# The last part's table comparison: one VectorE operation a column instead of one a piece

## The chip, the cores and the metric

One NeuronCore of a Trainium2 chip runs the whole program. The metric is the device time of one execution in microseconds; three executions of the kernel before took 2520.74, 2529.65 and 2549.91 us, so the median is 2529.65 us. Another execution was profiled, and all views below are of that one.

## What is computed

A graph layer on 12,500 nodes of 256 channels, and behind it a mixture-of-experts layer. Only the graph layer matters here, and of it the mean over edges:

```python
time_feat = relu(edge_attr @ W_time.T + b_time)          # 212,500 edges, 64 channels
sums   = segment_sum(time_feat, src, num_segments=n)     # by node
counts = segment_sum(ones, src, num_segments=n)
node_time_feat = sums / maximum(counts, 1.0)[:, None]
combined = concatenate([node_feat, node_time_feat], axis=-1)
fused = relu(combined @ W_fusion.T + b_fusion)
out   = x + fused @ W_up.T + b_up
```

The rest (layer norms, a shared MLP, four experts with a top-2 gate) follows on all nodes.

## The kernel before

**Two halves.** The first walks over the edges in 208 steps of 1024 edges, in four parts of 52 steps. TensorE makes the edge features, ScalarE cuts each into three bf16 pieces (high, middle, low), and TensorE moves the rows so that those of one bucket of 256 nodes stand together. GpSimd scatters them into a table in HBM, one table a part (`tables[k]`). The second half of the program (from `mean` on) works on the nodes, 25 groups of four tiles.

**Reading a table.** A part's table is read back in 80 loads. `load_table` on SyncE (lines 512 to 525) brings 441 KB a load into one of four buffers `tab` (NTB = 4). A load holds three chunks (CL = 3) of 128 rows of three blocks (BLOCK = 3), so nine columns (TC = 9) a load, and each column carries, beside its features, the low number of its node (0 to 255) in bf16, at `LO`, twice in a row. VectorE compares that number with a row of 0 to 255 (`iota_lo`): the result is a one-hot of 256 columns for each of the nine columns. `hot_piece` (lines 1074 to 1077) does it for one chunk, three columns, in one TENSOR_TENSOR of 768 elements a partition, into one of two buffers `hot`, one in the arena and one in the weights (`w_all`). TensorE multiplies the one-hots with the table's rows (`add_up`, line 676, 54 matmuls a load) into one of two PSUM banks, and VectorE adds the bank's three sums to `sums` at a column that it reads into a register (`add_chunk`, line 1097; `fetch_column`, line 1080).

**The order of the work.** Each engine runs a program written by hand. VectorE's unit is a turn (`turn(k, n)`): for each of three chunks it adds the chunk of load n-1, compares the chunk of load n+1, and fetches the next column. A turn's first add waits until TensorE has multiplied load n-1; its first comparison waits for load n+1 to land; TensorE multiplies load n meanwhile, once the adds of load n-2 are made (`s_added`) and its one-hots stand (`s_hot`). SyncE issues load t when TensorE is done with load t-4 (`s_sum_ps`, line 515).

The first three parts' turns are spread over the steps of the next part. The last part has no next part: its 80 loads run by themselves (`last_turns`), with no other work on VectorE and TensorE and none on ScalarE and GpSimd, and only then does the node half begin. In this document "the last part" is that stretch, from the first load's issue at 1735.9 us to the last add at 1920.3 us.

Of the kernel before, what the change touches and what calls it, by code (L numbers as in the profile page):

```python
# [11 lines left out]
BLOCK = 3  # L12
NODES_A_BUCKET = 256
# [13 lines left out]
def gnn_ffn(nc, x, src_e, src_g, attr, weights, dims, out):  # L27
    f32r, f16, u16 = mybir.dt.float32r, mybir.dt.float16, mybir.dt.uint16
    f32, bf16, i32 = mybir.dt.float32, mybir.dt.bfloat16, mybir.dt.int32
# [26 lines left out]
    CH, CL, CR = 128, 3, 1  # L56
# [30 lines left out]
    with ExitStack() as ctx:  # L87
# [3 lines left out]
        def sem(name):  # L91
            return ctx.enter_context(nc.semaphore(name))


        NATTR, NPAY, NROWS, NDEST, NTB, NSLOT, NXA, NIB = 3, 3, 9, 4, 4, 3, 3, 4
        s_w, s_src, s_src_g, s_src_rest, s_zero_ends, s_ends_up = sem("s_w"), sem("s_src"), sem("s_src_g"), sem("s_src_rest"), sem("s_zero_ends"), sem("s_ends_up")
        s_attr = [sem(f"s_attr{i}") for i in range(NATTR)]
        s_scatter = [sem(f"s_scatter{i}") for i in range(NROWS)]
# [12 lines left out]
        s_z, s_high, s_less_high, s_mid, s_less_mid, s_low, s_lo = (sem(f"s_{n}") for n in ("z", "high", "less_high", "mid", "less_mid", "low", "lo"))  # L111
        s_slot, s_begun, s_dest_ps, s_dest, s_moved, s_rows = (sem(f"s_{n}") for n in ("slot", "begun", "dest_ps", "dest", "moved", "rows"))
        s_b3, s_w1 = sem("s_b3"), sem("s_w1")
        s_hot, s_sum_ps, s_added = sem("s_hot"), sem("s_sum_ps"), sem("s_added")

        s_stat_a, s_mv_a, s_sd_a, s_rs_a = sem("s_stat_a"), sem("s_mv_a"), sem("s_sd_a"), sem("s_rs_a")
        s_xn_a, s_xs_a, s_xt_ps, s_xt_a = sem("s_xn_a"), sem("s_xs_a"), sem("s_xt_ps"), sem("s_xt_a")
# [72 lines left out]
        def carve(shape, dt, partitions=P):  # L190
            free = int(np.prod(shape))
            words = free if dt in (f32, i32) else (free + 1) // 2
            a = arena[0:partitions, top[0]:top[0] + words]
            top[0] += words
            assert top[0] <= ARENA, top[0]
            if dt != f32:
                a = a.bitcast(dt)[:, 0:free]
            if len(shape) == 1:
                return a
            names = "abcd"[:len(shape)]  # L200
            return a.rearrange(f"p ({' '.join(names)}) -> p {' '.join(names)}",
                               **dict(zip(names[1:], shape[1:])))
# [41 lines left out]
        dest = [carve([GS], i32) for _ in range(NDEST)]  # L244
        row_buf = [carve([BLOCK, PW], bf16) for _ in range(NROWS)]
        iota_lo = carve([NODES_A_BUCKET], bf16)
        shared_from = top[0]
        tab = [carve([CL, CR, ROW], bf16) for _ in range(NTB)]
        hot = [carve([TC, NODES_A_BUCKET], bf16), w_all[:, w1_at:w1_at + TC * NODES_A_BUCKET // 2].bitcast(bf16).rearrange("p (t c) -> p t c", c=NODES_A_BUCKET)]
# [85 lines left out]
        def pairs(a, n):  # L335
            return a.rearrange("p (c u) -> p c u", u=2).unsqueeze(1).to_broadcast([P, n, a.shape[1] // 2, 2])

        def each_pair(a, n):
            return a.unsqueeze(2).to_broadcast([P, a.shape[1], n // 2, 2])

        def in_pairs(a):
            return a.rearrange("p t (c u) -> p t c u", u=2)
# [159 lines left out]
        def sync_program(e):  # L502
            e.dma_start(src_i, src_e).then_inc(s_src, 16)
            e.dma_start(w_all[:], weights).then_inc(s_w, 16)

            def load_attr(n):
                if n >= NATTR:
                    e.wait_ge(s_z, n - NATTR + 1)
                e.dma_start(attr_in[n % NATTR][0:ONES_AT], attr[:, n, :, :]).then_inc(s_attr[n % NATTR], 16)

            row_reg = e.alloc_register("row")

            def load_table(k, n):
                t = sum_first[k] + n
                if n == 0:
                    e.wait_ge(s_size, size_no(k, "load_rows"))
                if t >= NTB:
                    e.wait_ge(s_sum_ps, CL * (t - NTB + 1))
                if n == 0:
                    for g in range(parts[k][1] * GS - NROWS, parts[k][1] * GS):  # L520
                        e.wait_ge(s_scatter[g % NROWS], scattered(g))
                    e.wait_ge(s_zero_ends, 16 * N_ZERO_WRITES * (k + 1))
                e.reg_load(row_reg, load_rows[0:1, t:t + 1])
                row = e.snap(row_reg, min_val=0, max_val=(loads[k] - 1) * CL * CH)
                e.dma_start(tab[t % NTB], tables[k][bass.ds(row, CL * CH), :].rearrange("(c p r) w -> p c r w", p=P, r=CR)).then_inc(s_table[t % NTB], 16)

            for n in range(NATTR):
                load_attr(n)
            for step in range(n_steps):
                if step and step + NATTR - 1 < NS:  # L530
                    load_attr(step + NATTR - 1)
                for a, name in node_at.get(step, []):
                    if name == "load":
                        if a >= NXA:
                            e.wait_ge(s_xs_a, a - NXA + 1)
                        else:
                            e.wait_ge(s_keys, 2 + NSORTS)
                        n = rows[a // TN][a % TN]
                        e.dma_start(xa[a % NXA][0:n, :], x[a * P:a * P + n, :]).then_inc(s_x[a % NXA], 16)
                for k, n in turn_at.get(step, []):  # L540
                    for m in turn_loads(k, n):
                        load_table(k, m)
                if step in ends_up_at:
                    k = ends_up_at[step]
                    e.wait_ge(s_size, size_no(k, "zero_idx"))
                    e.dma_start(zero_idx[k][ZERO_ROWS:2 * ZERO_ROWS, NSMALL:N_ZERO_WRITES], zero_idx[k][0:ZERO_ROWS, N_ZERO_WRITES:NZ]).then_inc(s_ends_up, 16)
                for a, name in node_at.get(step, []):
                    g, t = a // TN, a % TN
                    if name == "keep_x":
                        e.wait_ge(s_xs_a, a + 1)  # L550
                        e.dma_start(x_ln[g * P:(g + 1) * P, t * D:(t + 1) * D], xs_a).then_inc(s_xln[a % 2], 16)
                    if name == "store":
                        j = a // 2
                        e.wait_ge(s_fused_a, j + 1)
                        row = g * P + t // 2 * A
                        for i in range(2):
                            e.dma_start(fused_dram[row:row + A, i * P:(i + 1) * P], fused_a[j % 2][i * A:(i + 1) * A]).then_inc(s_fused_out[j % 2], 16)
            for k, n in last_turns:
                for m in turn_loads(k, n):
                    load_table(k, m)  # L560

            def load_xs(g):
                if g >= 2:
                    e.wait_ge(s_x1, landed_x1(g - 2))
                e.dma_start(xs[g % 2][:, 0:nt[g], :].rearrange("p t d -> p (t d)"), x_ln[g * P:(g + 1) * P, 0:nt[g] * D]).then_inc(s_xln_in[g % 2], 16)
                if g >= 2:
                    e.wait_ge(s_pre, g - 1)
                e.dma_start(fused_in[g % 2][0:nt[g] * A // 2], fused_dram[g * P:g * P + nt[g] * A // 2, :]).then_inc(s_fused_in[g % 2], 16)

            def landed_x1(g):  # L570
                return 2 * (g + 1)

            e.wait_ge(s_added, N_LOADS * CL)
            for a in range(NT - 2, NT):
                e.wait_ge(s_xln[a % 2], 16 * (a // 2 + 1))
            for j in range(NT // 2 - 2, NT // 2):
                e.wait_ge(s_fused_out[j % 2], 32 * (j // 2 + 1))
            load_xs(0)
            for i in range(NG + 1):
                if i + 1 < NG:  # L580
                    load_xs(i + 1)
                if i:
                    g = i - 1
                    full, r0 = full_tiles(g), g * TN * P
                    e.wait_ge(s_o, g + 1)
                    if full:
                        e.dma_start(out[r0:r0 + full * P, :].rearrange("(t p) d -> p t d", p=P), o[g % 2][:, 0:full, :]).then_inc(s_out[g % 2], 16)
                    if full < nt[g]:
                        e.dma_start(out[r0 + full * P:N, :], o[g % 2][0:rows[g][-1], full, :]).then_inc(s_out[g % 2], 16)
            for g in range(max(0, NG - 2), NG):  # L590
                e.wait_ge(s_out[g % 2], landed(g, x_dmas))
# [270 lines left out]
        def vector_program(e):  # L862
# [211 lines left out]
            def hot_piece(k, n, c):  # L1074
                t = sum_first[k] + n
                lo_of = tab[t % NTB].rearrange("p c r (h w) -> p (c r h) w", h=BLOCK)[:, c * PIECE:(c + 1) * PIECE, LO:LO + 2]
                e.tensor_tensor(in_pairs(hot[t % 2][:, c * PIECE:(c + 1) * PIECE]), pairs(iota_lo, PIECE), each_pair(lo_of, NODES_A_BUCKET), ALU.is_equal).then_inc(s_hot, 1)  # L1077

            def fetch_column(t, c):
                e.reg_load(regs[c], offs[0:1, t * CL + c:t * CL + c + 1])  # L1080
# [353 lines left out]
        def scalar_program(e):  # L1434
# [41 lines left out]
            for step in range(n_steps):  # L1476
# [53 lines left out]
                if moving:  # L1530
                    keep_rows(GS * (s - 1) + 3)

            def relu(g, name, out_sb, bias):
                u = hid_no(g, name)
                e.wait_ge(s_hid_ps, u)
                e.activation(out_sb[:, 0:nt[g] * P], bank[BH[(u - 1) % 2]][:, 0:nt[g] * P], ACT.Relu, bias=bias).then_inc(s_hid, 1)  # L1536
# [225 lines left out]
```

## Time and profile before

| | |
|---|---|
| median of three runs | 2529.65 us (2520.74 to 2549.91) |
| profiled execution | 2522.36 us |
| its span, first to last instruction | 2520.6 us, so 1.8 us lie around it |
| mean granted TensorE clock | 0.956 of full speed |
| the last part | 1735.9 to 1920.3 us, 184.4 us for 80 loads |

PE is TensorE's matmul, PEld its weight load, DVE VectorE, ACT ScalarE, POOL GpSimd, SP SyncE; DVEq and SPq are what the sequencers of VectorE and SyncE do. A row of a table of groups ends with the busy time in us and the mean duration of one in ns, then the idle time of the engine just before them and what ended it. Two VectorE instructions overlap at their ends, so the distance from start to start is shorter than a duration.

### The profile page before, as it was taken

Reading aid. Unit: us, or ns where it says so; the run is one execution under the profiler, and the core shown is the slowest. Engines: PE = TensorE matmul, PEld = TensorE weight load, DVE = VectorE, ACT = ScalarE, POOL = GpSimd, SP = SyncE. Lnnn points to the kernel's source line nnn. Section 1 sums busy time; section 2 is a strip of 40 time slices with the busy share of each in tenths; the row PEclk is TensorE's granted clock in tenths of the full one; section 3 lists DMA queues with packets and bytes.
Section 4 is the critical chain, followed back from the end, with each engine's and each line's share of the span. In section 5 each row is a group of like instructions: output and inputs, shape, how many; then the busy total and the mean of one; then the engine's idle time right before and its main releaser. Section 6 shows DMA issues by size and latency. Waiting matters only on the chain.

```text
span 2520.6 us, 78834 instructions
## 1 busy us (share of the span) xinstructions
PE 2198.8 (87%) x29502; PEld 1811.0 (72%) x29502; DVE 1871.7 (74%) x5694; ACT 1332.8 (53%) x2860; POOL 1175.3 (47%) x940
## 2 busy tenths in 40 slices
PE   5788777798999888989988899897887999999998
PEld 2566565687888777878877888786885666666665
DVE  9876876788888777888856777666996667666665
ACT  2667677665666665666665666552001444444443
POOL 0667766665666666666665666663001111111110
PEclk7889899999999999999999999998998999999999
DMA  2333434566667566667656667665773111111111
GB/s 73 98 104 114 157 125 125 162 194 181 211 204 213 159 186 183 189 208 213 204 152 181 187 195 216 200 186 154 207 211 105 38 57 57 41 54 57 49 47 34
DMA packets 251783, 361.19 MB, mean 143 GB/s; under 512 B 35216, under 2 KB 225354, under 8 KB 250222
## 3 DMA queue, kind: packets, MB, share of 16 engines
q1 hardware_dynamic: 207972, 236.08, 34.2%
q0 software_dynamic: 43200, 119.22, 12.9%
q8 instruction: 238, 3.90, 0.7%
q14 instruction: 139, 1.14, 0.2%
q10 hardware_dynamic: 234, 0.85, 0.1%
HBM read 208.01 MB, written 197.15 MB: 161 GB/s over the span
## 4 chain that ended last, share of the span: by engine, by line
PE 68%; DVE 8%; ACT 8%; issue 7%; DMA 3%; another core or an unknown queue 3%; DVEq 1%; POOL 0%; SPq 0%; ACTq 0%; POOLq 0%
PE moved L647 17%; PE bank L676 16%; PE bank L763 8%; PE bank L633 7%; PE moved L776 6%; PE bank L651 4%; DMA arena<-table 2%; ACT arena L1436 2%; PE bank L660 2%; ACT arena L1442 2%; PE bank L803 2%; DVE arena L995 1%; ACT arena L1536 1%; DVE arena L1176 1%
## 5 line engine op out<-in xcount | busy, mean ns | idle before, releaser
L1641 POOL DMA_INDIRECT table<-arena x832 | 1046.7, 1258 | 630.8 <-ACT arena L1442 356.6
L1442 ACT ACTIVATE arena<-moved 128x588 bf16<-128x588 f32 x832 | 545.6, 661 | 270.3 <-PE moved L647 185.1
L647 PE MATMUL moved<-arena 128*128 128x196 bf16 x4992 | 617.6, 260 | 25.9 <-ACT arena L1442 13.8
L647 PEld LDWEIGHTS moved<-arena 128*128 128x128 f16 x4992 | 462.9, 100 | 119.3 <-issue 35.7
L1436 ACT ACTIVATE arena<-bank 128x512 f32<-128x512 f32 x624 | 372.3, 597 | 317.1 <-remote 127.0
L1097 DVE TENSOR_TENSOR sums<-sums,bank 128x130 f32 x960 | 274.2, 286 | 293.1 <-PE bank L676 178.0
L1176 DVE TENSOR_TENSOR arena<-arena 128x3072 f16<-128x3072 f16 x208 | 364.5, 1753 | 46.3 <-PE moved L647 22.0
L676 PE MATMUL bank<-arena 128*128 128x64 bf16 (+1 forms) x8640 | 343.7, 194 | 58.4 <-issue 37.7
L676 PE MATMUL bank<-arena,w_all 128*128 128x64 bf16 (+1 forms) x8640 | 345.5, 195 | 45.7 <-issue 35.8
L676 PEld LDWEIGHTS bank<-arena 128*128 128x128 bf16 x8640 | 311.8, 98 | 71.1 <-issue 51.9
L676 PEld LDWEIGHTS bank<-arena,w_all 128*128 128x128 bf16 x8640 | 312.5, 99 | 61.6 <-issue 53.0
L1077 DVE TENSOR_TENSOR arena<-arena 128x768 bf16<-128x768 bf16 x480 | 264.5, 552 | 17.8 <-DMA arena<-table 17.2
L1077 DVE TENSOR_TENSOR w_all<-arena 128x768 bf16<-128x768 bf16 x480 | 264.2, 552 | 4.9 <-DMA arena<-table 4.3
L633 PE MATMUL bank<-w_all,arena 97*128 97x192 f32 (+1 forms) x1248 | 248.9, 339 | 11.0 <-ACT arena L1436 5.6
L651 PE MATMUL bank<-arena,minus_ident 128*128 128x512 bf16 x416 | 173.6, 417 | 88.1 <-ACT arena L1436 65.5
L1657 POOL TENSOR_TENSOR arena<-arena 128x4 f32<-128x4 f32 (+1 forms) x25 | 25.1, 1006 | 448.2 <-DVE arena L1347 448.2
L1536 ACT ACTIVATE arena<-bank,w_all 128x512 f32<-128x512 f32 (+1 forms) x225 | 152.2, 677 | 139.5 <-PE bank L763 108.6
L633 PEld LDWEIGHTS bank<-w_all,arena 97*128 97x128 f32 x1248 | 212.9, 202 | 15.5 <-issue 13.9
L763 PE MATMUL bank<-held,w_high 128*128 128x512 f32 (+1 forms) x600 | 221.8, 419 | 1.0 <-ACT arena L1536 0.5
L1648 POOL TENSOR_TENSOR arena<-arena,w_all 128x1024 f32<-128x1024 f32 (+1 forms) x25 | 57.6, 2304 | 226.1 <-DMA arena<-x_ln 189.8
L776 PE MATMUL moved<-w_all,arena 128*128 128x256 f32 x588 | 142.3, 384 | 18.4 <-DVE arena L1365 18.4
L776 PEld LDWEIGHTS moved<-w_all,arena 128*128 128x128 f32 x588 | 107.9, 190 | 44.3 <-DVE arena L1365 30.7
(234 smaller groups left out, 2613.3 us busy)
## 6 DMA issues: line engine op xcount, KB each, us to landing
arena<-table SPq DMA_DIRECT2D x320, 441.0 KB
arena<-in_attr SPq DMA_DIRECT2D x208, 144.0 KB
table<-arena POOLq DMA_INDIRECT x832
x_ln<-arena SPq DMA_DIRECT2D x98, 128.0 KB
arena<-in_x SPq DMA_DIRECT2D x97, 128.0 KB
arena<-x_ln SPq DMA_DIRECT2D x24, 512.0 KB, 4.6
out_rows<-arena SPq DMA_DIRECT2D x24, 512.0 KB, 3.4
fused_node<-arena SPq DMA_DIRECT2D x98, 32.0 KB
```

Of the source, the lines that this page charges most:

```text
L633: mm = e.matmul(bank[ZB][:, q * 3 * A:q * 3 * A + w], attr_in[s % NATTR][0:ONES_AT + 1, q, :], wt[:, 0:w], start=q == 0, stop=True, skip_g ...
L647: mm = e.matmul(moved8[:, 4 * (n % 2) + h, 0:PW], slot_hot[s % NSLOT][:, t, h * P:(h + 1) * P], upper(s, 0, PW)[:, t, :], start=j == 0, st ...
L651: return e.matmul(z, minus_ident[:], upper(s, c0, A), start=False, stop=True, skip_group_check=True)
L676: mm = e.matmul(ps[:, v * SW:v * SW + w], one_hot, tab[t % NTB][:, c, r, c0 + at:c0 + at + w], start=i == 0 and at == 0, stop=i == CR * BL ...
L763: mm = e.matmul(bank[BH[(u - 1) % 2]][:, 0:w], weight(a, k), yt_halves[b][:, k, 0:w], start=i == 0, stop=i == len(terms) - 1)
L776: mm = e.matmul(half(BO, t), lhs[:, t * P:(t + 1) * P], rhs, start=first and t % 2 == 0, stop=done, skip_group_check=True)
L1077: e.tensor_tensor(in_pairs(hot[t % 2][:, c * PIECE:(c + 1) * PIECE]), pairs(iota_lo, PIECE), each_pair(lo_of, NODES_A_BUCKET), ALU.is_equa ...
L1097: e.tensor_tensor(d, d, sum_bank(t, c), ALU.add).then_inc(s_added, 1)
L1176: e.tensor_tensor(in_pairs(slot_hot[s % NSLOT]), pairs(iota_16, TS), each_pair(code8, BLOCK * P), ALU.is_equal).then_inc(s_slot, 1)
L1436: return e.activation(part_of_pay(s, c0, A), z, ACT.Relu)
L1442: e.activation(row_buf[n % NROWS], moved8[:, 4 * (n % 2):4 * (n % 2) + 3, 0:PW], ACT.Copy).then_inc(s_rows, 1)
L1641: e.indirect_dma_start(out=tables[k], out_offset=bass.IndirectOffsetOnAxis(ap=dest[s % NDEST][:, a:a + 1], axis=0), in_=row_buf[n % NROWS] ...
```

## The change

Only the last part changes. For each of its loads ScalarE copies the nine low numbers into a small fp32 tensor `lo_f` (three buffers of 128 x 9, NLOF = 3), in a loop behind all its edge steps. VectorE then makes a chunk's one-hots with three TENSOR_SCALAR instructions of 256 columns, each comparing `iota_lo` (bf16) with one column of `lo_f` as a scalar of each partition. The last part has 720 of these in place of 240 comparisons of 768. The semaphore `s_lo_f` counts ScalarE's copies: VectorE waits for it ahead of a load's first comparison, and SyncE ahead of reusing a `tab` buffer. `lo_f` takes 27 words of the arena ahead of `tab` and the first `hot`, which stand 108 bytes further on.

```diff
+        lo_f = [carve([TC], f32) for _ in range(NLOF)]
...
                     e.wait_ge(s_sum_ps, CL * (t - NTB + 1))
+                    if k == LAST and n >= NTB:
+                        e.wait_ge(s_lo_f, n - NTB + 1)
...
             def hot_piece(k, n, c):
...
-                e.tensor_tensor(in_pairs(hot[t % 2][:, c * PIECE:(c + 1) * PIECE]), pairs(iota_lo, PIECE), each_pair(lo_of, NODES_A_BUCKET), ALU.is_equal).then_inc(s_hot, 1)
+                if k < LAST:
+                    e.tensor_tensor(in_pairs(hot[t % 2][:, c * PIECE:(c + 1) * PIECE]), pairs(iota_lo, PIECE), each_pair(lo_of, NODES_A_BUCKET), ALU.is_equal).then_inc(s_hot, 1)
+                    return
+                if c == 0:
+                    e.wait_ge(s_lo_f, n + 1)
+                for i in range(c * PIECE, (c + 1) * PIECE):
+                    ins = e.tensor_scalar(hot[t % 2][:, i, :], iota_lo, lo_f[n % NLOF][:, i:i + 1], None, ALU.is_equal)
+                ins.then_inc(s_hot, 1)
...
+            for n in range(loads[LAST]):
+                t = sum_first[LAST] + n
+                e.wait_ge(s_table[t % NTB], 16 * (t // NTB + 1))
+                if n >= NLOF:
+                    e.wait_ge(s_hot, CL * (t - NLOF + 1))
+                e.activation(lo_f[n % NLOF], tab[t % NTB].rearrange("p c r (h w) -> p (c r h) w", h=BLOCK)[:, :, LO], ACT.Copy).then_inc(s_lo_f, 1)
```

On VectorE, one turn of the last part (add of a chunk, comparison, fetch of a column, and the register arithmetic that the add's address needs, shown as ISA) stands before as:

```order
L1097 TENSOR_TENSOR sums<-sums,bank 128x130
L1077 TENSOR_TENSOR arena<-arena 128x768 [waits s_sum_ps,s_table2]
L1080 TENSOR_LOAD offs
L1095 ISA [waits s_added]
L1097 TENSOR_TENSOR sums<-sums,bank 128x130
L1077 TENSOR_TENSOR arena<-arena 128x768
L1080 TENSOR_LOAD offs
L1095 ISA [waits s_added]
```

and the same turn now (the lines are ten further on, 1097 is 1107):

```order
L1107 TENSOR_TENSOR sums<-sums,bank 128x130
L1086 TENSOR_SCALAR arena<-arena 128x256 [waits s_lo_f,s_sum_ps,s_table2]
L1086 TENSOR_SCALAR arena<-arena 128x256 x2
L1090 TENSOR_LOAD offs
L1105 ISA [waits s_added]
L1107 TENSOR_TENSOR sums<-sums,bank 128x130
L1086 TENSOR_SCALAR arena<-arena 128x256 x3
L1090 TENSOR_LOAD offs
L1105 ISA [waits s_added]
```

One instruction between two adds has become three, the first of a load with one more semaphore; everything else keeps its place. On ScalarE the last evacuation of the edge half (line 1442, now 1452) was followed by the node half (line 1549); now the 80 copies (line 1548) stand between:

```order
L1452 ACTIVATE arena<-moved 128x588 [waits s_scatter3,s_moved]
L1548 ACTIVATE arena<-arena 128x9 [waits s_table0]
L1548 ACTIVATE arena<-arena 128x9 [waits s_table1]
L1548 ACTIVATE arena<-arena 128x9 [waits s_table2]
L1548 ACTIVATE arena<-arena 128x9 [waits s_hot,s_table3]
```

From the fourth on a copy waits also for the comparisons of three loads earlier, which used its buffer. TensorE's and GpSimd's orders are the same as before.

## Rows read from the trace of the kernel before

**Rows 1.** The page: the span and the busy time of each engine.
```profile
span 2520.6 us, 78834 instructions
```

**Rows 2.** Busy time of each engine in the last part (count in brackets), clock, DMA.
```profile
core 0: us, PE busy (x) PEld busy (x) DVE busy (x) ACT busy (x) POOL busy (x), PEclk, DMA share, GB/s
1735.90:1917.00 181.10, 152.14 (x4266) 143.52 (x4266) 162.67 (x474) 0.00 (x0) 0.00 (x0) 0.97 0.73 203
```

**Rows 3.** Groups of instructions of VectorE, 1735.9 to 1920 us.
```profile
L1097 DVE TENSOR_TENSOR sums<-sums,bank 128x130 f32 x240 | 68.1, 284 | 8.6 <-PE bank L676 7.1 <-issue 0.5 <-DVE sums L1097 0.2
L1077 DVE TENSOR_TENSOR w_all<-arena 128x768 bf16<-128x768 bf16 x120 | 66.1, 552 | 4.6 <-DMA arena<-table 4.3
L1077 DVE TENSOR_TENSOR arena<-arena 128x768 bf16<-128x768 bf16 x120 | 66.1, 552 | 13.8 <-DMA arena<-table 13.5
```

**Rows 4.** Timeline of VectorE in the last part: start us, duration us, line, operands.
```profile
1792.59 0.28 DVE L1097 TENSOR_TENSOR sums<-sums,bank 128x130 f32 x1
1792.79 0.55 DVE L1077 TENSOR_TENSOR arena<-arena 128x768 bf16<-128x768 bf16 x1
1793.25 0.28 DVE L1097 TENSOR_TENSOR sums<-sums,bank 128x130 f32 x1
...
1794.12 0.55 DVE L1077 TENSOR_TENSOR arena<-arena 128x768 bf16<-128x768 bf16 x1
1795.71 0.29 DVE L1097 TENSOR_TENSOR sums<-sums,bank 128x130 f32 x1 [1.03 <-PE bank L676]
```

**Rows 5.** Waits, 1735.9 to 1920 us: total us, times, longest us.
```profile
PEld bank L676 <- issue: 19.6, 51, 2.0
DVE arena L1077 <- DMA arena<-table: 13.5, 7, 10.9
PE bank L676 <- DVE sums L1097: 10.9, 30, 1.0
DVE w_all L1077 <- DMA arena<-table: 4.3, 9, 1.0
```

**Rows 6.** Chain that ended last, two loads of the last part: start us, us, what.
```profile
1761.33 1.88 PE bank L676 x54
1763.23 0.27 SPq L523
1763.67 5.39 DMA arena<-table
...
1775.35 4.43 DMA arena<-table
```

**Rows 7.** Groups of TENSOR_SCALAR on VectorE, whole span, by shape.
```profile
L971 DVE TENSOR_SCALAR arena<-arena 128x416 bf16<-128x416 bf16 x196 | 45.5, 271 | 48.5 <-PE bank L601 37.1 <-remote 8.1 <-issue 3.2
L1360 DVE TENSOR_SCALAR arena<-arena 128x256 f32<-128x256 f32 x98 | 33.9, 408 | 1.2 <-POOL arena L1657 1.2
L1373 DVE TENSOR_SCALAR arena<-arena 128x512 int32<-128x512 int32 x48 | 20.2, 421 | 2.7 <-ACT arena L1584 2.7
L914 DVE TENSOR_SCALAR arena<-bank,real_col,big_col 128x208 f32<-128x208 f32 x4 | 2.0, 490 | 0.1
L874 DVE TENSOR_SCALAR arena<-bank 128x208 int32<-128x208 f32 x4 | 1.5, 366 | 0.0
L911 DVE TENSOR_SCALAR arena<-arena 128x240 bf16<-128x240 f32 x4 | 1.4, 338 | 0.0
```

**Rows 8.** Timeline of VectorE, 3.3 to 3.7 us and 8.2 to 8.9 us.
```profile
3.35 0.28 DVE L1125 TENSOR_SCALAR arena<-arena 104x256 f32<-104x256 f32 x1
3.55 0.28 DVE L1126 CAST arena<-arena 104x256 int32<-104x256 f32 x1
...
8.22 0.26 DVE L971 TENSOR_SCALAR arena<-arena 128x416 bf16<-128x416 bf16 x1
8.40 0.22 DVE L995 TENSOR_TENSOR arena<-arena 104x128 uint16<-104x128 uint16 x1
```

**Rows 9.** Timeline of VectorE, 1931 to 1932 us: three of one line, merged.
```profile
1931.24 1.06 DVE L1360 TENSOR_SCALAR arena<-arena 128x256 f32<-128x256 f32 x3 [1.16 <-POOL arena L1657]
```

**Rows 10.** Group of instructions of ScalarE that copies low numbers, whole span.
```profile
L1463 ACT ACTIVATE arena<-arena 128x16 f32<-128x16 bf16 x208 | 43.9, 211 | 0.0
```

**Rows 11.** Register loads of VectorE's sequencer: ns min/median/max.
```profile
L1080 DVEq TENSOR_LOAD <-offs x960: 297/304/1323, 467.9 to 1918.3; - x192
```

More of the change, by code:

```diff
@@ L92, in sem @@
             return ctx.enter_context(nc.semaphore(name))
-        NATTR, NPAY, NROWS, NDEST, NTB, NSLOT, NXA, NIB = 3, 3, 9, 4, 4, 3, 3, 4
+        NATTR, NPAY, NROWS, NDEST, NTB, NSLOT, NXA, NIB, NLOF = 3, 3, 9, 4, 4, 3, 3, 4, 3
         s_w, s_src, s_src_g, s_src_rest, s_zero_ends, s_ends_up = sem("s_w"), sem("s_src"), sem("s_src_g"), sem("s_src_rest"), sem("s_zero_ends"), sem("s_ends_up")
@@ L113, in gnn_ffn @@
         s_b3, s_w1 = sem("s_b3"), sem("s_w1")
-        s_hot, s_sum_ps, s_added = sem("s_hot"), sem("s_sum_ps"), sem("s_added")
+        s_hot, s_sum_ps, s_added, s_lo_f = sem("s_hot"), sem("s_sum_ps"), sem("s_added"), sem("s_lo_f")
         s_stat_a, s_mv_a, s_sd_a, s_rs_a = sem("s_stat_a"), sem("s_mv_a"), sem("s_sd_a"), sem("s_rs_a")
```

## The prediction

> **What bounds the kernel now.** The change touches one stretch, so I read that stretch and little else. The page gives the span, 2520.6 us [rows 1]; the profiled execution as a whole took 2522.36 us, 7.3 us under the median of the runs shown (2529.65). The busy time by stretch shows the last part [rows 2]: of 181.10 us VectorE is busy 162.67, TensorE 152.14, ScalarE and GpSimd nothing, and the DMA engines 0.73 of the time. The reader is to see that VectorE is the fullest engine here, at 90%, and that nothing else is full.
>
> The groups of this stretch give VectorE's work and its idle time [rows 3]: 240 adds and 240 comparisons; idle 8.6 us ahead of the adds, 4.6 and 13.8 us ahead of the comparisons, 27.0 us together. The longest wait, 10.9 us [rows 5], is the one for the first load, ahead of any work, so 16.1 us of idle lie between the first comparison and the last add.
>
> The timeline gives the pace [rows 4]: an add starts at 1792.59, a comparison at 1792.79, the next add at 1793.25. An add thus holds VectorE 0.20 us and a comparison 0.465, less than their durations because neighbours overlap by some 0.08. A turn without a wait takes 3 x (0.20 + 0.465) = 2.0 us; 80 turns are 160 us. The last part takes 184.4 us, so VectorE's own pace is most of it, and the rest is waits. They are of two kinds. Some turns wait for a load to land: 16 in all, 17.8 us with the first one [rows 5]. The chain shows why [rows 6]: TensorE multiplies a load in 1.88 us, SyncE issues the next 0.44 later (1763.23 to 1763.67), and it lands after 4.43 to 5.39 us (the chain has 13 such landings in this stretch, of 3.53 to 5.39). Other turns wait for TensorE, which itself stands still now and then for its instructions (19.6 us in 51 pieces [rows 5]; one of them lies behind the 1.03 us wait at 1795.71 [rows 4]).
>
> **The change part by part.** (1) Removed: 240 comparisons at 0.465 us of VectorE's time, 111.6 us.
>
> (2) Added: 720 TENSOR_SCALARs of 256 bf16 columns with a scalar from memory. No row shows one, so the price is put together. First without the scalar. The bf16 form with a constant, 416 columns (line 971), holds VectorE from 8.22 to 8.40, 0.18 us [rows 8]. Four-byte forms cost 278 ns at 256 columns (the 0.28 of line 1125 [rows 8]) and 421 at 512 [rows 7], 0.56 ns a column; a 416-column instruction at that rate would last 278 + 160 x 0.56 = 368 ns, and the bf16 one lasts 271 [rows 7], so bf16 goes at about half of that rate, 0.28 ns a column. 256 columns in place of 416 take 0.045 off: 0.135 us. Now the scalar. From PSUM with 208 columns, line 914 with two scalars from memory takes 490 ns and line 874 with constants 366 [rows 7]: 62 ns a scalar. Line 911, with one, takes 338 ns where 240 four-byte columns would take 269: 69 ns. Line 1360, with two, takes 408 where line 1125 takes 278: 65 ns. And it isn't hidden by the neighbour: three of line 1360 take 1.06 us [rows 9], so (1.06 - 0.41) / 2 = 0.325 from start to start, where a constant one of that shape takes 0.20 (3.35 to 3.55 [rows 8]). So a comparison of one column holds VectorE 0.135 + 0.062 = 0.197 us, and three of them 0.59 where one took 0.465: 0.125 more a chunk, 0.375 a turn, 30 us over 240 chunks. Bounds: with a scalar for nothing 0.135 (three are 0.405, 14 us less than now); at the four-byte rate 0.20 + 0.062 = 0.262 (three are 0.79, 77 us more). I take 0.197, as the three pairs of rows agree on the scalar within 7 ns and line 971 is the same operation in the same type.
>
> The Trainium skill, in "VectorE: DVE Perf Modes", section "The perf-mode tier table (the rule you actually need)", puts a bf16 tensor_scalar at four elements a cycle and tensor_tensor at two, and the errata section of that page gives 58 cycles plus the elements over that rate. By it, as an estimate, nine of the new ones take 9 x (58 + 64) / 0.96 GHz = 1.14 us and three old ones 1.38, so VectorE would gain 0.24 us a turn, 19 us in all. Here the rows at hand speak against it: the same page's terms make 0.19 us of line 1360's shape, and the trace has 0.325, which is two scalars more.
>
> (3) VectorE's turn becomes 3 x (0.20 + 0.59) = 2.38 us. How much of the 30 us does its idle time take up? Both waits give way. For the landing: a load's comparison starts 0.20 into a turn, the turn's last add ends at 2 x 0.79 + 0.28, and TensorE needs 1.88 behind it, so a buffer is free 3.55 us after its comparison began (3.3 before). Four turns less this less 0.44 leave a load 5.5 us to land, where they left 4.3; the chain's landings of 3.53 to 5.39 fit. For TensorE: two turns are now 4.76 us against 3.74 from a turn's start to the end of the multiplication that the turn after next needs, a slack of 1.0 us where it was 0.5, so that only its longest stalls (up to 2.0 [rows 5]) still show. Of the 16.1 us I leave 4 (1.2 us while the first two turns fill, the rest at the longest stalls): 12 go. Bounds: 7 to 14.
>
> (4) ScalarE's 80 copies: the nearest row is its copy of 16 low numbers, 211 ns [rows 10]. ScalarE has nothing else in this stretch [rows 2], and a copy needs its load and the comparisons of three loads earlier, which stand two turns ahead. So a load is usable some 0.3 us (copy and two semaphores) after landing: 5.5 less 0.3 is still 5.2 to land in. Value: 0.3 for the first load, whose landing nothing hides; bounds 0.3 and 5 (0.3 on each of the 16 turns that waited for a landing). Queued behind VectorE's new wait are the adds of the same turn; its condition falls before theirs.
>
> (5) SyncE's added wait, behind TensorE's release: the copy it asks for was made before the comparison that TensorE has already used, so it never waits; nothing. The moved buffers: nothing, as comparisons into the arena and into the weights take the same 552 ns [rows 3]. (6) The column fetch, 0.304 us of the sequencer [rows 11], stood under a comparison of 0.465 and stands behind three instructions of 0.197. If the sequencer gets two instructions ahead of the engine it stays hidden; if only one, 0.1 us of it shows in each of 160 chunks, 16 us. I take 0, since the fetch before was hidden with the same number of instructions around it.
>
> Sum: +30 - 12 + 0.3 = +18 us; I round to +16, as the overlap at the ends of waits (some 2 us of VectorE's busy time) goes with them. Against its own time that is 2522.4 + 16 = 2538; carried onto the median, 2529.65 + 16 = 2546 us. Own range: the scalar form at 0.185 to 0.21 us (+22 to +39), idle time taken up 14 to 7, the fetch up to 16: +8 to +40, near +16.
>
> **Rivals.** (A) Slower: the scalar is fp32, and VectorE drops to the four-byte rate for the whole instruction. For it: every row with a scalar from memory has fp32 data (lines 914, 1360) or one fp32 side (911), so no row shows bf16 at its fast rate beside an fp32 scalar. Against it: lines 911 and 1360 lose no rate by their scalars. Price: 0.262 an instruction, a turn of 3 x (0.20 + 0.79) = 2.96 us, +77 - 14 = +63: 2593 us. It decides from the first comparison. The Trainium skill, "Vector Engine (DVE) Microarchitecture Reference", section 5.1, asks for two-byte sources and destinations for four a cycle; read strictly, with the scalar as a source, it says this rival.
>
> (B) Level: the scalar's read overlaps the stream, the form costs 0.135, and a turn's floor falls to 3 x (0.20 + 0.405) = 1.82 us. Then the landing takes over: 0.44 + 4.7 (a middling landing) + 0.3 + (2 x 0.61 + 0.28 + 1.88 - 0.20 = 3.2) = 8.6 us for four buffers, 2.16 a load against 184.4 / 80 = 2.30 now. That saves at most 11 us, and TensorE's stalls take some of it: -5, 2525 us. For it: it needs only that 62 ns be latency. Against it: line 1360's start-to-start.
>
> (C) More than the forecast: the fetch shows (6), or the copies delay each load (4): +25 to +40, about 2560.
>
> **How the numbers follow.** Forecast 0.60, A 0.13, B 0.15, C 0.12. A measurement here tells about 1% (25 us) from no change. A is slower by over that, C mostly, and of the forecast's own spread the upper sixth: 0.13 + 0.09 + 0.08 = 0.30 slower. B and the rest of the forecast lie within 1%. Faster by over 1% would need 25 us of a stretch in which TensorE alone is busy 152 us: 0.02. The range runs from B's 2525 less a little to half way between C and A; the tail beyond is most of A.
>
> **What would show it.** After: the comparisons' group has 720 instructions of about 280 ns, starting 0.197 apart (0.135 would be B, 0.262 A). VectorE's turn is 2.38 us, and its idle time between the first comparison and the last add falls to about 4 us, with hardly a wait for a landing. ScalarE's copies last about 0.21 us and never end a wait of VectorE but at the start. The last part takes about 200 us and all else the same. Wrong would be: waits for ScalarE in every turn, a gap between the third comparison and the next add (C), or a node half that moves.

## The result, and the profile after

The changed kernel takes 2541.46 us (median of 42 runs, 2529.01 to 2556.73), the one before on the same chips 2525.25 us (42 runs). The ratio is 1.0062, interval 1.0049 to 1.0075: slower by 15.7 us (12.4 to 18.9). The forecast was +16 us as the likeliest value, and a move of less than 1% as the likeliest outcome. The profiled execution took 2542.36 us.

Busy time by engine in the last part of the changed kernel:

```profile
core 0: us, PE busy (x) PEld busy (x) DVE busy (x) ACT busy (x) POOL busy (x), PEclk, DMA share, GB/s
1745.00:1940.60 195.60, 147.76 (x4320) 140.09 (x4320) 190.08 (x960) 17.52 (x80) 0.00 (x0) 0.98 0.67 188
```

The stretch runs from 1745.0 to 1940.6 us: 195.5 us from the first issue to the end of the last add, against 184.4. VectorE is now busy 190.08 of 195.60 us, 97% where it was 90% [rows 2]; the DMA share fell from 0.73 to 0.67, TensorE makes the same 4320 matmuls (rows 2 end 3 us before the last add, so they count 4266) and ScalarE has 17.5 us of new work. VectorE's groups in that stretch:

```profile
L1086 DVE TENSOR_SCALAR arena<-arena 128x256 bf16<-128x256 bf16 x360 | 80.4, 280 | 11.4 <-ACT arena L1548 11.4
L1086 DVE TENSOR_SCALAR w_all<-arena 128x256 bf16<-128x256 bf16 x360 | 80.4, 279 | 0.0
L1107 DVE TENSOR_TENSOR sums<-sums,bank 128x130 f32 x240 | 67.7, 282 | 1.6 <-PE bank L679 0.8 <-DVE sums L1107 0.2 <-issue 0.2
```

720 comparisons of 280 ns stand where 240 of 552 did [rows 3]. The idle time ahead of the first comparison is 11.4 us, where the wait was 10.9; of the 16.1 us behind it, 1.6 are left. Its timeline shows the pace:

```profile
1800.30 0.28 DVE L1107 TENSOR_TENSOR sums<-sums,bank 128x130 f32 x1
1800.50 0.67 DVE L1086 TENSOR_SCALAR arena<-arena 128x256 bf16<-128x256 bf16 x3
1801.09 0.28 DVE L1107 TENSOR_TENSOR sums<-sums,bank 128x130 f32 x1
...
1802.66 0.28 DVE L1107 TENSOR_TENSOR sums<-sums,bank 128x130 f32 x1
```

Three comparisons are merged into one row of 0.67 us. From one to the next they are (0.67 - 0.28) / 2 = 0.195 us apart, and the next add starts 0.59 behind the first of them, where it was 0.465 [rows 4]. A turn is three such steps, 1800.30 to 1802.66, 2.36 us, and there is no gap between the third comparison and the add. The waits say what is left:

```profile
ACT arena L1548 <- DMA arena<-table: 164.9, 75, 9.0
PE bank L679 <- DVE sums L1107: 41.6, 77, 0.9
...
DVE arena L1086 <- ACT arena L1548: 11.4, 1, 11.4
...
DVE sums L1107 <- PE bank L679: 0.8, 2, 0.4
PEld bank L679 <- issue: 0.4, 2, 0.3
```

VectorE waits for ScalarE's copy once, at the first load, and never again for a landing; now it is TensorE that waits, for VectorE, in 77 of 80 loads. Nobody is left on the path but VectorE. The last of these rows is the surprise: TensorE's pauses under "issue" (time in which it waited for nothing that the profile shows) were 19.6 us in 51 pieces [rows 5] and are 0.4 in 2.

The 51 pieces are of two kinds, as the trace of the kernel before shows. 34 of them, 8.5 us, stand ahead of a load's first weight load, nearly all of 0.24 us; in the changed kernel the pause at that place counts as a wait for VectorE, which now ends it. The other 17, 11.1 us, stand inside a load, and these point to the arrival of instructions: in all twelve profiles of this document they fall on only 26 of the 4320 weight loads, and the distances between these are multiples of 124 to 125. The instructions themselves arrive in pieces at that rate, 35 for the stretch, one for every 123 weight loads (the row is that of the kernel before: packets, MB, share of 16 engines):

```profile
q8 instruction: 35, 0.57, 1.3%
```

Below, a "stop" is one inside a load: 17 of them, 11.1 us, before, and 2, 0.4 us, now.

Of the 20.0 us between the two profiled executions 11.1 lie in the last part, 9.1 ahead of it and none behind (the node half takes 600.3 and 600.0 us). Experiments e9 and e10 take up the 9.1.

### The profile page after: what moved, and what is told of

Read it like the earlier page. It is cut to its first block, busy times and chain, and to the rows that moved or that the text cites. A ratio compares the mean times of both kernels' runs of the same rounds, so it can differ in the third digit from the quotient of the medians.

```text
span 2540.5 us, 79547 instructions
## 1 busy us (share of the span) xinstructions
PE 2191.0 (86%) x29502; PEld 1799.4 (71%) x29502; DVE 1898.3 (75%) x6174; ACT 1350.6 (53%) x2940; POOL 1176.6 (46%) x940
## 4 chain that ended last, share of the span: by engine, by line
PE 68%; DVE 12%; issue 7%; ACT 7%; another core or an unknown queue 3%; DVEq 2%; DMA 0%; POOL 0%; ACTq 0%; SPq 0%; POOLq 0%
PE moved L650 17%; PE bank L679 15%; PE bank L766 8%; PE bank L636 7%; PE moved L779 6%; PE bank L654 4%; PE bank L663 2%; DVE w_all L1086 2%; DVE arena L1086 2%; ACT arena L1446 2%; PE bank L806 2%; DVEq L1090 2%; DVE sums L1107 2%; ACT arena L1452 1%
## 5 line engine op out<-in xcount | busy, mean ns | idle before, releaser
L679 PE MATMUL bank<-arena,w_all 128*128 128x64 bf16 (+1 forms) x8640 | 335.2, 194 | 52.8 <-issue 29.8
L679 PEld LDWEIGHTS bank<-arena,w_all 128*128 128x128 bf16 x8640 | 303.8, 98 | 67.1 <-issue 41.3
L636 PEld LDWEIGHTS bank<-w_all,arena 97*128 97x128 f32 x1248 | 214.0, 203 | 10.9 <-issue 8.9
L1081 DVE TENSOR_TENSOR arena<-arena 128x768 bf16<-128x768 bf16 x360 | 198.2, 552 | 3.7 <-DMA arena<-table 3.5
L1081 DVE TENSOR_TENSOR w_all<-arena 128x768 bf16<-128x768 bf16 x360 | 198.3, 552 | 0.5 <-issue 0.5
```

Source lines behind the costliest of these rows:

```text
L636: mm = e.matmul(bank[ZB][:, q * 3 * A:q * 3 * A + w], attr_in[s % NATTR][0:ONES_AT + 1, q, :], wt[:, 0:w], start=q == 0, stop=True, skip_g ...
L679: mm = e.matmul(ps[:, v * SW:v * SW + w], one_hot, tab[t % NTB][:, c, r, c0 + at:c0 + at + w], start=i == 0 and at == 0, stop=i == CR * BL ...
```

## The experiments

Theory V: VectorE's own instructions carry the time, at 62 ns a scalar from memory (one value a partition, read from a tensor and not written into the instruction). Its rivals: S, ScalarE's copies and the added waits; M, the moved buffers; and for the waits of the kernel before, L (landings) against I (TensorE's stops). "The last part" of a run is read from its trace, from the issue of the first load to the end of the last add.

| run | ratio to before | last part, us | begins at, us |
|---|---|---|---|
| before | 1 | 184.4 | 1735.9 |
| changed | 1.0062 (1.0049 to 1.0075) | 195.5 | 1745.0 |
| e1 copies alone | 1.0017 (0.9992 to 1.0042) | 184.5 | 1751.6 |
| e2 moved buffers | 1.0002 (0.9976 to 1.0028) | 177.7 | 1737.3 |
| e3 constant | 1.0017 (0.9989 to 1.0045) | 184.6 | 1751.6 |
| e4 bf16 scalar | 1.0071 (1.0042 to 1.0099) | 195.5 | 1732.2 |
| e5 four-byte row | 1.0252 (1.0196 to 1.0307) | 242.3 | 1741.9 |
| e6 half the columns | not timed, one profile | 188.3 | 1746.6 |
| e7 one chunk in three | not timed, one profile | 186.9 | 1748.9 |
| e8 six buffers | 0.9977 (0.9947 to 1.0006) | 174.3 | 1726.7 |
| e9 before, again | not timed, one profile | 181.6 | 1766.1 |
| e10 copies alone, again | 1.0033 (1.0009 to 1.0057) | 186.1 | 1753.7 |

**e1, the copies and waits without the comparison.** Edit against the changed kernel:

```diff
-                if k < LAST:
-                    e.tensor_tensor(in_pairs(hot[t % 2][:, c * PIECE:(c + 1) * PIECE]), pairs(iota_lo, PIECE), each_pair(lo_of, NODES_A_BUCKET), ALU.is_equal).then_inc(s_hot, 1)
-                    return
-                if c == 0:
+                if k == LAST and c == 0:
                     e.wait_ge(s_lo_f, n + 1)
-                for i in range(c * PIECE, (c + 1) * PIECE):
-                    ins = e.tensor_scalar(hot[t % 2][:, i, :], iota_lo, lo_f[n % NLOF][:, i:i + 1], None, ALU.is_equal)
-                ins.then_inc(s_hot, 1)
+                e.tensor_tensor(in_pairs(hot[t % 2][:, c * PIECE:(c + 1) * PIECE]), pairs(iota_lo, PIECE), each_pair(lo_of, NODES_A_BUCKET), ALU.is_equal).then_inc(s_hot, 1)
```

> The copies and their waits alone, with the comparison of before. Theory V (the time comes from VectorE's own comparisons, 0.375 us more a turn): turns of 2.0 us and waits for landings as before, up to 0.3 us longer each, so the last part takes 184 to 189 us and the kernel 0 to +5 us on the one before. Theory S (ScalarE's copy and the added wait carry the time): the last part takes about 195 us as with the whole change, +11 to +16 us.

The last part takes 184.5 us, which is no support for S; e4 below decides it. The longest waits of VectorE in it:

```profile
DVE arena L1082 <- ACT arena L1543: 15.1, 10, 11.2
DVE sums L1102 <- PE bank L679: 5.5, 9, 0.9
DVE w_all L1082 <- ACT arena L1543: 3.6, 7, 1.0
```

Without the first load's, the waits for a copy are 7.5 us in 16 turns, where before waited 6.9 for landings in 15 [rows 5].

**e2, the buffers moved and nothing else.** The kernel before with one line:

```diff
+        lo_f = [carve([TC], f32) for _ in range(3)]
```

> The kernel before with the 27 words ahead of the buffers and nothing else: all buffers stand 108 bytes further on, in all four parts. Theory V: no change, ratio 0.998 to 1.002, last part 184 us. Theory M (moved buffers make the edge half longer, by the 9 us that the profile of the changed kernel shows ahead of its last part): +5 to +9 us, all of it ahead of the last part.

The ratio is 1.0002, -6 to +7 us, so M gets no support, and the 9 us that it was to explain lie outside the interval (5 us, the lower end of its range, don't). What was not expected: this last part takes 177.7 us with the same instructions as before's 184.4. Its VectorE turns without a wait are the same 2.01 us; the difference is in the waits behind the first comparison, 4.4 us for landings and 3.5 for TensorE, where before had 6.9 and 7.1. TensorE stops as often inside a load, 17 times, but for 7.1 us in place of 11.1.

**e3, a constant in place of the scalar from memory.**

```diff
-                    ins = e.tensor_scalar(hot[t % 2][:, i, :], iota_lo, lo_f[n % NLOF][:, i:i + 1], None, ALU.is_equal)
+                    ins = e.tensor_scalar(hot[t % 2][:, i, :], iota_lo, float(i), None, ALU.is_equal)
```

> The change with a constant in place of the scalar from memory (so it leaves out the comparison with the row's number; copies and waits stay). Theory V: an instruction holds VectorE 0.135 us in place of 0.197, a turn's floor is 1.82 us, the landing loop becomes the bound at some 2.16 us a load, and the last part takes 173 to 184 us: -11 to 0 us on the kernel before. If the scalar costs nothing at the engine and 0.197 is the form's own price: 195 us, as with the change.

One row of its timeline:

```profile
1850.07 0.49 DVE L1086 TENSOR_SCALAR arena<-arena 128x256 bf16<-128x256 bf16 x3
```

(0.49 - 0.22) / 2 = 0.135 us apart (220 ns is its group's mean), as put together in the prediction's part 2; with the scalar it is 0.195, so the scalar costs 60 ns of VectorE's time an instruction. And yet the last part stays at 184.6 us, a little above the range expected, and the kernel at +4 us (-3 to +11) on the one before. The expected floor of 1.82 us a turn isn't reached: the fastest full turn takes 1.92, the median 1.94 and the mean 2.23. Two things hold it. One is VectorE's own sequencer, which fetches the next column and makes the add's address. In no kernel does an add start sooner than 0.047 us behind the end of that register arithmetic; in the changed kernel the typical distance is 0.35 to 0.41, but in e3 it is 0.047 or 0.048 for 156 of the 159 adds of two chunks in three. These adds start 0.16 and 0.21 us behind the third comparison in place of 0.135, 0.10 us a turn, 8 us in 80 turns. The other is the waits:

```profile
DVE arena L1086 <- ACT arena L1548: 16.2, 7, 11.9
...
PEld bank L679 <- issue: 14.6, 49, 1.0
```

A cheaper comparison alone gets nothing here that the runs can tell: of the 0.18 us a turn that the constant saves, the fetch of the column takes 0.10 back, and what is left VectorE spends waiting for landings and for TensorE.

**e4, the scalar in bf16, straight from the landed table.** No copy, no `lo_f`, no added wait. Edit against the kernel before:

```diff
+                if k < LAST:
...
+                for i in range(c * PIECE, (c + 1) * PIECE):
+                    ins = e.tensor_scalar(hot[t % 2][:, i, :], iota_lo, lo_of[:, i - c * PIECE, 0:1], None, ALU.is_equal)
+                ins.then_inc(s_hot, 1)
```

> The change with the scalar read straight from the landed table in bf16, without ScalarE's copy, its tensor and its waits. Theory V: the price is the scalar's, whatever its type, so 0.197 us an instruction, turns of 2.36 us, the last part 195 us (0.3 less than with the change): +11 to +16 us on the kernel before. Theory S: without copies back to 184 us. If the type of the scalar costs: below 0.197 us.

The last part takes 195.5 us, to the tenth what the whole change takes, at 277 ns an instruction. The scalar's type is no part of the price, and the copies are none of the result: the whole slowdown is there without ScalarE.

**e5, rival A's rate, with four-byte data.** The row of 0 to 255 in fp32:

```diff
-                    ins = e.tensor_scalar(hot[t % 2][:, i, :], iota_lo, lo_f[n % NLOF][:, i:i + 1], None, ALU.is_equal)
+                    ins = e.tensor_scalar(hot[t % 2][:, i, :], iota_chunk[:, 0:NODES_A_BUCKET], lo_f[n % NLOF][:, i:i + 1], None, ALU.is_equal)
```

> The change with the row of 0 to 255 read as fp32 in place of bf16 (result the same). Theory V with the rate of the prediction's part 2: 0.262 us an instruction, a turn of 2.96 us, no waits, the last part about 243 us: +59 to +64 us on the kernel before (this is rival A's price, made on purpose). If VectorE ran at the four-byte rate already, or were not the bound: no change against the changed kernel, 195 us.

```profile
1850.43 0.87 DVE L1086 TENSOR_SCALAR w_all<-arena 128x256 bf16<-128x256 f32 x3
1851.22 0.28 DVE L1107 TENSOR_TENSOR sums<-sums,bank 128x130 f32 x1
```

(0.87 - 0.35) / 2 = 0.26 us apart (group mean 351 ns), a turn of 2.96, a last part of 242.3, +64 us (49 to 77). So 0.195 is the fast rate of two-byte data, with an fp32 scalar beside it, and the last part follows VectorE's turn one to one above 2.36 us: 80 turns of 0.60 more are 48 us, and 46.8 were measured against the changed kernel.

**e6, half the columns.**

```diff
-                    ins = e.tensor_scalar(hot[t % 2][:, i, :], iota_lo, lo_f[n % NLOF][:, i:i + 1], None, ALU.is_equal)
+                    ins = e.tensor_scalar(hot[t % 2][:, i, 0:P], iota_lo[:, 0:P], lo_f[n % NLOF][:, i:i + 1], None, ALU.is_equal)
```

> The change with 128 columns an instruction in place of 256 (the upper half of each bucket's one-hots is left out, its old content stays). Theory V with a scalar of fixed price and 0.28 ns a column: 0.196 - 0.036 = 0.160 us from start to start, a turn's floor of 2.05 us, and the waits come back, last part 178 to 186 us. If the price goes with the columns: 0.10 us.

```profile
1850.23 0.57 DVE L1086 TENSOR_SCALAR arena<-arena 128x128 bf16<-128x128 bf16 x3
```

(0.57 - 0.25) / 2 = 0.16 us apart, as V has it: 0.035 us belong to 128 columns, and 0.125 to the instruction and its scalar whatever the width. The last part, 188.3 us, came out 2 above the range given for it.

**e7, the change for one chunk in three.**

```diff
-                if k < LAST:
+                if k < LAST or c:
```

> The change for the first chunk of each load only, the other two compared as before; copies and waits stay. VectorE's work grows by 0.125 x 80 = 10 us, less than its idle time. Theory V with idle time that takes up work: turn floor 2.13 us, last part 178 to 187 us, level with before. If added work goes straight to the end: 184 + 10 = 194 us.

186.9 us, within the range and at its upper end: a third of the change adds 10 us of VectorE's work and 2.5 us to before's 184.4. That fits idle time that takes work up. But before's own last part varies by more than that (181.6 us in e9), so this one profile doesn't settle it; the changed kernel does, with 1.6 us of idle time left of 16.1.

**e8, what the kernel before waits for.** Six table buffers in the last part, two of them where the moves' one-hots (`slot_hot`) lay:

```diff
+        last_tab = tab + [arena[:, slot_from + i * TW:slot_from + (i + 1) * TW].bitcast(bf16).rearrange("p (c r w) -> p c r w", c=CL, r=CR) for i in range(NLAST - NTB)]
...
+                if k == LAST:
+                    e.wait_ge(s_sum_ps, CL * max(t - NLAST + 1, sum_first[k]))
```

> The kernel before, with six table buffers in the last part in place of four (two lie where the moves' one-hots lay, which are done by then). Theory L (what keeps the last part from VectorE's 2.01 us a turn is the landing of loads): no waits for a landing, last part 166 to 172 us, -8 to -16 us on the kernel before. Theory I (it is TensorE's stops for its instructions): landings no longer wait, but the last part stays at 176 to 184 us, 0 to -6 us.

```profile
PEld bank L695 <- issue: 17.6, 49, 1.1
...
DVE arena L1096 <- DMA arena<-table: 11.1, 1, 11.1
...
DVE sums L1116 <- PE bank L695: 6.1, 11, 1.0
```

No landing is waited for but the first, and TensorE's stops are as many as ever (18 inside a load, 9.7 us). 174.3 us lies between the two theories' ranges: landings and stops both had a share. It is the fastest version made, but 0.9977 (0.9947 to 1.0006) doesn't tell it from the kernel before.

**e9 and e10, the 9 us ahead of the last part.** The first eight experiments show a pattern: with ScalarE's copies in the program the last part began at 1741.9 us or later, without them at 1737.3 or earlier. Theory E: the copies, though they stand behind the edge half, lengthen it. e9 is the kernel before as it is, e10 is e1 as it is.

> The kernel before, profiled once more. In the profiles so far the last part of kernels with the old comparison took 177.7 (e2) and 184.4 us, and it began between 1726.7 and 1751.6 us: 1726.7 to 1737.3 in the four kernels without ScalarE's copies, 1741.9 to 1751.6 in the six with them. If the spread belongs to every execution: a last part of 176 to 186 us and a beginning anywhere in 1725 to 1752 us. Theory E (the copies lengthen the edge half, though they stand behind it): the beginning lies at or below 1738 us.

> The copies and waits alone (e1) once more, timed in more rounds, on the same chip as the kernel before. Theory E: the edge half is some 10 us longer, ratio about 1.004 to 1.005, and the last part begins at 1742 us or later. Theory V: ratio within 0.0025 of 1, and the beginning anywhere in 1725 to 1752 us.

The unchanged kernel began its last part at 1766.1 us, later than any run with copies (and later than the 1752 expected of it), so the pattern is no evidence for E, and the 9.1 us between the two profiles need no other cause than the edge half's own spread. But e10 is 1.0033 (1.0009 to 1.0057) and not within 0.0025 of 1: the copies, with their waits and the moved buffers, cost the old comparison 8 us (2 to 14), with e1 giving -2 to +11. The last parts, 184.5 and 186.1 us against 177.7, 181.6 and 184.4 without copies, leave room for some 4 of that; against the 177.7 of e2 alone, which has its buffers at the same place, they leave 7 to 8. Where the time lies was not settled. With the new comparison, where VectorE is the bound, the copies show no such cost: without them (e4) the ratio is 1.0071, with them 1.0062, and the last part is 195.5 us in both.

## Why the prediction was right

*The form's price* (part 2). 0.197 us an instruction and about 280 ns were forecast; 0.195 and 280 were measured, and e3, e5 and e6 confirm its pieces one by one: 0.135 without the scalar, 60 ns for it, some 0.27 ns a column in bf16. The scalar's price came from rows of other operations in other types [rows 7], and it held because e4 shows that the type has no part in it. The estimate by the Trainium skill's "VectorE: DVE Perf Modes" (its tier table and its errata section) agrees with the trace for the constant form, 127 ns against the 135 measured, and not for the form used, 195: VectorE lost 0.36 us a turn where that estimate gave it 0.24, and the measurement decides.

*The turn* (part 3). 2.38 us forecast, 2.36 measured; 28 us of added work in 80 turns, not 30.

*The idle time taken up* (part 3). Mis-sized: 12 us were forecast with bounds of 7 to 14, and 14.5 of 16.1 went. The step that failed is "only its longest stalls still show": it took all 51 of TensorE's pauses for stops that stay as they are, and asked how many a slack of 1.0 us hides. 34 of them were the pause ahead of each load, and the 17 inside a load didn't hide, they ceased: 2 are left, 0.4 us. VectorE's busy time in the whole stretch rose by 25.3 us, from 164.8 to 190.1 (some 2.5 less than the 28 of start-to-start work, as before's waits had already cost the overlap beside them). 25.3 - 14.5 and 0.5 more for the first load make 11.3, against the 11.1 us between the two profiled last parts.

*From there to the measured 15.7 us.* Before's last part is not one number: 177.7, 181.6 and 184.4 us in three profiles of the same instructions, where the changed one has hardly a wait left to vary. 195.5 is 11 to 18 us above them, 14.3 above their mean, and the interval of the measured difference is 12.4 to 18.9. So that the likeliest value came out within half a microsecond is in part luck, two errors that nearly cancel: too little idle time taken up, and a profiled execution of before that was at the slow end of three for this stretch. The mechanism, VectorE's dearer comparisons less the idle time that they fill, is what the runs show.

*The copies* (part 4). 219 ns against the row's 211, one wait of VectorE at the start, as forecast. *SyncE's added wait* (part 5): forecast never to wait; it shows once, for 0.8 us, without effect. *The column fetch* (part 6): no gap between the third comparison and the add, so 0 was right and rival C's first half fell; e3, with comparisons 0.06 us shorter, shows that the fetch wasn't far from showing. *Rival A*: its price was right (63 forecast, 64 measured in e5) and its condition didn't hold; section 5.1 of the "Vector Engine (DVE) Microarchitecture Reference" of the Trainium skill, read strictly, made the scalar a source, and e4 with e5 shows that it isn't one for the rate. *Rival B*: the scalar's read doesn't overlap, but had it done so, e3 shows the result: level, without the 5 us gained, as its floor of 1.82 us a turn left out the fetch.

## What to carry to other kernels

Before cutting one instruction into several with a scalar from memory, count the scalar: 60 ns of VectorE's time each here, which makes three narrow instructions 0.59 us where the one wide one was 0.465. Read the price from start-to-start distances of a pair that differs only in the scalar, in any shape the trace has. And where an engine is 90% busy with its idle time in small pieces, added work is first paid from that idle time, and a cheaper instruction may gain nothing until the other waits are gone: here 28 us of work cost 16, and comparisons 14 us cheaper in sum (e3) gained none that could be measured.

## What was not expected of the hardware

TensorE's stops cease as the pace falls, in the same 54 matmuls a load. Inside a load there are 12 to 18 of them, 7 to 11 us, in each of the six profiles at VectorE's 2.01 us a turn, whether with the copies, the moved buffers, six buffers or none of these; 14 and 6.2 us at 2.07 (e6), 8 and 5.0 at 2.12 (e7), 2 and 0.4 us at 2.36, and none at 2.36 in e4 and 2.96 in e5. A faster VectorE doesn't bring more of them: e3 has 11, 6.0 us, at 1.94. That slower loads leave the next piece of instructions time to arrive would fit, but was not tried. And the edge half varies by 39 us between profiles (1726.7 to 1766.1 at its end), the kernel before alone by 30, while the node half keeps to 600 us within 1: two profiles of such a kernel are better compared stretch by stretch than by their spans.
